# Last attention of a transformer in a new order of work, with named PSUM banks and its first pair begun inside the stage ahead

**Profile.** How to read it: one execution, slowest core, us unless ns; L and a number is a source line. 1 busy time by engine, 2 the same in 40 slices (tenths; PEclk the granted TensorE clock), 3 DMA queues, 4 the chain that set the end, 5 groups by cost and what they waited for, 6 DMA issues and landing times.

```text
span 1182.4 us, 33160 instructions
## 1 busy us (share of the span) xinstructions
PE 1029.9 (87%) x12406; PEld 831.0 (70%) x12406; DVE 787.7 (67%) x1885; ACT 545.1 (46%) x1043; POOL 243.3 (21%) x255
## 2 busy tenths in 40 slices
PE   5679999988999996999899999889998886889857
PEld 5458888866777775788678877667787764567625
DVE  6576677486777776555677577487767686566457
ACT  1224344645556554334465665456565532334233
POOL 4564222122222222321100000000000122333100
PEclk9978999999999998999999999999999997888769
DMA  9200000000000000000000000000000000000001
GB/s 362 121 2 1 0 0 0 1 2 2 1 0 0 0 1 1 2 0 2 1 2 0 0 0 2 2 2 0 0 0 1 1 1 1 1 0 0 1 0 36
DMA packets 5924, 16.20 MB, mean 14 GB/s; under 512 B 729, under 2 KB 4962, under 8 KB 5218
## 3 DMA queue, kind: packets, MB, share of 16 engines
q1 hardware_dynamic: 5858, 15.29, 3.3%
HBM read 14.24 MB, written 1.05 MB: 13 GB/s over the span
## 4 chain that ended last, share of the span: by engine, by line
PE 58%; DVE 14%; issue 14%; DVEq 8%; POOL 3%; ACT 3%; POOLq 1%; ACTq 0%
PE banks L1734 8%; PE banks L1807 5%; PE banks L1779 4%; PE banks L1441 4%; PE banks L909 3%; PE banks L1767 3%; PE banks L1136 3%; PE banks L1356 3%; PE banks L1795 2%; PE banks L1484 2%; PE banks L1558 2%; DVE xn L333 1%; PE banks L899 1%; PE banks L1471 1%; PE banks L2234 1%
## 5 line engine op out<-in xcount | busy, mean ns | idle before, releaser
L355 POOL TENSOR_TENSOR rstd<-var,nhalf 128x2 f32<-128x2 f32 x64 | 44.8, 700 | 329.4 <-DVE var L326 322.0
L1742 ACT ACTIVATE work<-banks 128x512 f32<-128x512 f32 x128 | 74.9, 600 | 70.6 <-PE banks L1734 70.6
L1337 ACT ACTIVATE work<-work 128x1024 f32<-128x1024 f32 x64 | 67.8, 1060 | 49.2 <-DVEq L1333 31.7
L1734 PE MATMUL banks<-xT_all,weights 128*128 (+1 forms) x384 | 86.2, 380 | 2.3 <-ACT work L1856 1.8
L1890 DVE TENSOR_TENSOR work<-banks,neg_mask 128x512 f32<-128x512 f32 x64 | 40.8, 686 | 63.2 <-PE banks L1767 61.5
L1734 PEld LDWEIGHTS banks<-xT_all,weights 128*128 128x128 f32 x384 | 71.5, 190 | 13.7 <-ACT work L1856 2.6
L947 ACT ACTIVATE work<-banks,weights 128x256 f32<-128x256 f32 x128 | 53.6, 472 | 56.8 <-PE banks L899 56.0
L1356 PE MATMUL banks<-ident,work 128*128 128x128 f32 x512 | 69.8, 290 | 10.8 <-DVE work L1347 8.1
L1356 PEld LDWEIGHTS banks<-ident,work 128*128 128x128 f32 x512 | 62.6, 150 | 18.6 <-DVE work L1347 9.2
L1807 PEld LDWEIGHTS banks<-weights,work 128*128 128x128 f32 x512 | 60.0, 196 | 14.8 <-ACT work L1856 14.8
L909 PE MATMUL banks<-weights,work 128*128 128x128 f32 x512 | 63.1, 276 | 4.9 <-DVE work L1027 4.5
(11 more groups left out here) (335 smaller groups left out, 2337.9 us busy)
## 6 DMA issues: line engine op xcount, KB each, us to landing
weights<-wpack SPq DMA_DIRECT2D x1, 5381.5 KB, 31.9
weights<-wpack SPq DMA_DIRECT2D x1, 2060.0 KB, 13.0
weights<-wpack SPq DMA_DIRECT2D x1, 2049.0 KB, 17.4
weights<-wpack SPq DMA_DIRECT2D x1, 1160.5 KB, 19.7
x_all<-x_in SPq DMA_DIRECT2D x2, 512.0 KB, 4.9
ctxT_all<-ctxT_in SPq DMA_DIRECT2D x1, 1024.0 KB, 6.1
out<-x_all SPq DMA_DIRECT2D x8, 128.0 KB, 1.8
rows<-rows_in SPq DMA_DIRECT2D x1, 832.0 KB
```

The source lines that it names most:

```text
L1337: act.activation(sm[:, u, :], sm[:, u, :], ACT.Exp, scale=scale).then_inc(h["exp"].sem, 1)
L1734: ins = pe.matmul(bank(ring.bank(f"qk{c}"))[:, j * PT:(j + 1) * PT], wt[:, 2 * (c % 4) + j, :], cols(src, p), start=True, stop=True)
L1742: act.activation(dst.rearrange("p c t -> p (c t)"), bank(ring.bank(f"qk{c}")), ACT.Copy) \
```

**Timings so far.**

| what | before |
|---|---|
| median of 3 runs | 1184.57 us (1181.39 to 1186.33) |
| profiled execution, its own time | 1184.13 us |
| its span | 1182.4 us |
| busy share of the span: PE, DVE, ACT, POOL | 87%, 67%, 46%, 21% |
| one attention pass, 1072.0 to 1085.4: busy PE, DVE, ACT, POOL | 13.07, 8.83, 5.56, 4.79 |
| granted TensorE clock in that pass | 0.87 |
| start of the attention, 1001.0 to 1016.9: busy PE, and the clock | 9.10, 0.75 |

**Task.**

```python
def _L3_xattn_ref(q, k, v, Wq, bq, Wk, bk, Wv, bv, Wo, bo):
    ...
    Q = (q @ Wq.T + bq).reshape(B, S, H, D).transpose(0, 2, 1, 3)     # H = 16, D = 8, S = 64
    K = (k @ Wk.T + bk).reshape(B, S, H, D).transpose(0, 2, 1, 3)
    V = (v @ Wv.T + bv).reshape(B, S, H, D).transpose(0, 2, 1, 3)
    scores = jnp.einsum('bhqd,bhkd->bhqk', Q, K) / jnp.sqrt(jnp.float32(D))
    ...
    probs = jax.nn.softmax(scores, axis=-1)
    out = jnp.einsum('bhqk,bhkd->bhqd', probs, V)
    out = out.transpose(0, 2, 1, 3).reshape(B, S, E)
    return out @ Wo.T + bo
...
x = x + _L2_ffn_ref(_layernorm(x), L2_ffn_ternary_weight, ...)
x = x + _L3_xattn_ref(_layernorm(x), ctx_1024, ctx_1024, ...)
```

**Change tried.** Banks get fixed names and places. In a pass of the loop TensorE now begins with the heads of p-1, then does the second half's scores of p, the heads turned, the queries and keys of p+1, the first turned probabilities, the output product, the values, then the first half's scores of p+1, and last the second half's turned probabilities. In `heads` the loops over the batch b and the head pair hp change places, so that neighbouring products write different halves of the partitions. VectorE and ScalarE follow that order, and the closing of the former pair (`divided`, the residual) lies between the two softmax halves. Queries, spread keys and first scores of pair 0 move into the end of the ternary stage; the keys of pair 0 are spread there by eight ScalarE activations and not by GpSimd. The diff is cut to its core.

```diff
     def bank_free(self, p, name):
 
         j = self.names.index(name)
+        if self.banks:
+            same = [k for k, n in enumerate(self.names) if self.banks[n] == self.banks[name]]
+            at = same.index(j)
+            return self._emptied(p, same[at - 1], 0 if at else 1)
         if j >= self.ring:
             return self._emptied(p, j - self.ring, 0)
         last = max(k for k in range(len(self.units)) if k % self.ring == j % self.ring)
...
-        att3.one = stage(scores4 + [("qk", "a"), ("p00", "a"), ("p01", "a"), ("v", "v"), ("p10", "a"), ("p11", "a")], 1)
-        att3.body = stage(scores4 + [("o", "v"), ("qk", "a"), ("p00", "a"), ("p01", "a"), ("oT", "a"), ("v", "v"),
-                                   ("p10", "a"), ("p11", "a")], PAIRS - 2)
-        att3.epi = stage(scores4 + [("o", "v"), ("p00", "a"), ("p01", "a"), ("oT", "a"), ("v", "v"), ("p10", "a"),
-                                    ("p11", "a"), ("o_last", "v"), ("oT_last", "a")], 1)
+        banks3 = {"s00": 2, "s01": 3, "s10": 0, "s11": 1, "o": 4, "qk": 5, "p00": 2, "p01": 3, "v": 4, "p10": 0,
+                  "p11": 1, "o_last": 4}
+        queries1, first2, second2 = [("qk", "a")], [("s00", "v"), ("s01", "v")], [("s10", "v"), ("s11", "v")]
+        turned3, turned4 = [("p00", "a"), ("p01", "a"), ("v", "v")], [("p10", "a"), ("p11", "a")]
+        att3.pro = stage(queries1 + first2, 1, banks=banks3)
+        att3.one = stage(second2 + queries1 + turned3 + first2 + turned4, 1, banks=banks3)
+        att3.body = stage([("o", "v")] + second2 + queries1 + turned3 + first2 + turned4, PAIRS - 2, banks=banks3)
...
-        tbank = bank(5)[:, 0:PT].rearrange("p (u d) -> p u d", u=2)
+        tbank = bank(4)[:, 0:PT].rearrange("p (u d) -> p u d", u=2)
...
                 turn_normed(pe, outer_turn(p))
+            att3_queries(pe, att3.pro, 0, 0)
             turn_normed(pe, tern_turn(PAIRS - 3))
             ternary(PAIRS - 2)
             turn_normed(pe, outer_turn(PAIRS - 1))
+            att3_scores(pe, att3.pro, 0, 0, 0)
             turn_normed(pe, tern_turn(PAIRS - 2))
...
+            att3_queries_taken(act, att3.pro, 0)
+            act.drain()
+            for k in range(8):
+                ins = act.activation(kx[:, :, k, :], k3.rearrange("p (c k) -> p c k", c=4), ACT.Copy,
+                                     scale=headmask8[:, k:k + 1])
+            ins.then_inc(h3["spread"].sem, 2)
             store_turned(act, tern_turn(PAIRS - 3), PAIRS - 3)
             store_rounded(PAIRS - 1)
+            act.preload_act_table(ACT.Exp)
             store_turned(act, tern_turn(PAIRS - 2), PAIRS - 2)
...
             last_norm(PAIRS - 2)
+            v.tensor_copy(vx[:, :, 16:18], parity[:, None, :].to_broadcast([P, 32, 2]))
             v.drain().then_inc(inputs_used, 2 * PAIRS)
             clipped(PAIRS - 1)
+            soft_in(v, att3.pro, 0, 0, 0, None, h3)
             ternary_added(PAIRS - 1)
+            soft_in(v, att3.one, 0, 0, 1, None, h3)
             last_norm(PAIRS - 1)
...
+            g.drain().then_inc(staged, 2 * PAIRS)
+            stage_inputs(g, att3, 0)
             take_root_of(g, tern_root(PAIRS - 1), third)
-            g.drain().then_inc(staged, 2 * PAIRS)
...
+        turned_filled = Handoff("l3_turned_filled", 1)
+        turned_taken = Handoff("l3_turned_taken", 1)
+        obank = bank(6)[:, PT:2 * PT]
...
+        def att3_free(ring, i, name):
 
             s = att3
-            for ring in (s.pro, s.one, s.body, s.epi):
-                if eng is nc.tensor:
-
-                    eng.wait_ge(act_emptied, ring.base["a"])
-                    eng.wait_ge(dve_emptied, ring.base["v"])
-                if ring is s.pro:
-                    part(ring, 0, -1, None)
-                elif ring is s.one:
-                    part(ring, 0, 0, 1)
-                elif ring is s.body:
-                    part(ring, 0, 1, None)
-                    with eng.Fori(2, PAIRS - 1) as p:
-                        part(ring, p - 1, p, 2)
-                else:
-                    part(ring, 0, PAIRS - 1, 2)
+            if ring is s.one and name == "qk":
+                return s.pro.emptied(0, "qk")
+            if ring is s.one and name == "v":
+                return ring.emptied(0, "s10")
+            if ring is s.epi and name in ("o", "p00", "p01"):
+                return s.body.emptied(PAIRS - 3, {"o": "v", "p00": "s00", "p01": "s01"}[name])
+            return ring.bank_free(i, name)
+
+        def att3_queries(pe, ring, i, p):
...
+        def att3_scores(pe, ring, i, p, u):
+            pe.wait_ge(*h3["spread"].at(p, u + 1))
+            for half in range(2):
+                settle(pe)
+                pe.wait_ge(*att3_free(ring, i, f"s{u}{half}"))
+            settle(pe)
+            for b in range(2):
...
             def heads(ring, i, p, name):
 
+                settle(pe)
                 pe.wait_ge(*h3["values"].at(p, 1))
                 settle(pe)
-                pe.wait_ge(*ring.bank_free(i, name))
+                pe.wait_ge(*att3_free(ring, i, name))
                 settle(pe)
                 for u in range(2):
-                    for b in range(2):
-                        for hp in range(8):
+                    for hp in range(8):
+                        for b in range(2):
                             a = (8 * u + hp) * 18
                             ins = pe.matmul(bank(ring.bank(name))[b * S:(b + 1) * S, a:a + 18],
                                             pT[:, u, hp, b * S:(b + 1) * S], vx5[:, u, b, hp, :],
                                             start=True, stop=True)
                 ins.then_inc(banks_filled, 1)
 
...
+            def result(p):
                 settle(pe)
-                pe.wait_ge(*ring.bank_free(i, name))
+                pe.wait_ge(*turned_taken.at(p, 1))
                 for u in range(2):
-                    ins = pe.transpose(bank(ring.bank(name))[:, u * P:(u + 1) * P], o3[:, u, :], ident[:])
-                ins.then_inc(banks_filled, 1)
-
-            def result(ring, i, name):
-                pe.wait_ge(*ring.emptied(i, name))
-                for u in range(2):
-                    pe.matmul(ybank[:, u, :], ones[:], rows[0:1, ROWS.index("l3_bo"), :], start=True, stop=False)
+                    bias_row(pe, ybank[:, u, :], "l3_bo")
                     ins = pe.matmul(ybank[:, u, :], o3T[:, u * P:(u + 1) * P], w("l3_wo"), start=False, stop=True)
                 ins.then_inc(y_filled, 1)
 
...
+            def part(ring, i, p, turn):
+                if ring is s.body:
+                    pe.wait_ge(*ring.emptied_before(i, "p11"))
+                elif ring is s.epi:
+                    pe.wait_ge(*s.body.emptied(PAIRS - 3, "p11"))
                 if ring is not s.one:
-                    result(ring, i, "oT")
-                probs_turned(pe, ring, i, p, 1, h3["exp"])
+                    heads(ring, i, p - 1, "o")
+                att3_scores(pe, ring, i, p, 1)
+                if ring is not s.one:
+                    heads_turned(ring, i, "o")
+                if ring is not s.epi:
+                    settle(pe)
+                    att3_queries(pe, ring, i, p + 1)
+                settle(pe)
+                att3_probs_turned(pe, ring, i, p, 0)
+                if ring is not s.one:
+                    result(p - 1)
+                if turn:
+                    settle(pe)
+                    turn_normed(pe, g_of(s, p) - 1)
+                settle(pe)
+                values(ring, i, p)
+                if ring is s.one:
+                    turn_normed(pe, g_of(s, p))
+                settle(pe)
+                if ring is not s.epi:
+                    att3_scores(pe, ring, i, p + 1, 0)
+                    settle(pe)
+                att3_probs_turned(pe, ring, i, p, 1, inputs_used)
                 if ring is s.epi:
                     turn_normed(pe, g_of(s, p))
                     pe.wait_ge(*ring.emptied(i, "p11"))
-                    settle(pe)
                     heads(ring, i, p, "o_last")
-                    heads_turned(ring, i, "oT_last", "o_last")
-                    result(ring, i, "oT_last")
-            steps3(pe, part)
+                    heads_turned(ring, i, "o_last")
+                    result(p)
+
+            part(s.one, 0, 0, False)
+            part(s.body, 0, 1, False)
+            with pe.Fori(2, PAIRS - 1) as p:
+                part(s.body, p - 1, p, True)
+            part(s.epi, 0, PAIRS - 1, True)
...
+        def att3_queries_taken(act, ring, i):
+            act.wait_ge(banks_filled, ring.filled(i, "qk"))
+            bk = bank(ring.bank("qk"))
+            act.activation(q3, bk[:, 0:PT], ACT.Identity, bias=w("l3_qkvb")[:, 0:1])
+            act.activation(k3, bk[:, PT:2 * PT], ACT.Identity, bias=w("l3_qkvb")[:, 1:2]) \
+                .then_inc(act_emptied, 1)
...
             def part(ring, i, p, turn):
-                if ring is s.pro:
-                    queries(ring, i)
```

(216 more changed lines are left out.)

10 lines of the change are left out of this document (3 added, 7 removed).

**Forecast.** The prediction took TensorE to bound the attention's passes. Savings of 6 us in seven passes, 8 at the start and about 2.9 at the end made 17 us: 1184.6 less 17, about 1167 us, range 1156 to 1179.

**Outcome.** The edit saved 1.5% of the run time.

The changed kernel takes 1164.33 us (median of 4 runs, 1162.31 to 1168.32) against 1182.98 us for the kernel before, run beside it (1180.24 to 1186.33). The ratio is 0.9845, with a 95% interval of 0.9806 to 0.9884: faster by 1.5%. The profiled executions have spans of 1163.2 and 1182.4 us.

What follows compares the result with a forecast made beforehand.

Steps and rivals of the forecast that it cites:

- the end: Last heads after the loop, 5.82 us at the low clock: alternating column halves saves about 2.9 us.
- the heads' time: Heads' 64 instructions in each pass: alternating halves brings 51 ns each to 27, 3.29 us to 1.7, 1.6 us less.
- the limit of a pass: Attention's passes: TensorE, busy 13.07 us of 13.4, is the limit; only less TensorE time shortens a pass.
- the start's gain: Pair 0's queries, spread, first scores and softmax half lie under the ternary tail: 8 us saved.
- the passes: Seven attention passes: shorter heads less the new wait leave about 0.8 us a pass, 6 us in all.
- The new wait ahead of the heads: In each pass, heads directly follow the second turned probabilities; ScalarE's copies end 0.76 us late, formerly covered by scores.
- over 3 us of TensorE work ahead of each softmax half: Order of the passes: this much TensorE work ahead of each softmax half and each spread hides them.
- The way to the other side: Alternation gives nothing, waits add 1.5 us a pass, a delayed ternary tail eats the start's gain: about 1192 us; slower 0.06.

**Why the prediction was right, and which of its steps were wrong.**

The prediction was 1167 us, by a sum of 17 us; the kernel takes 1164.33, 18.65 us less than before. Direction and total are right. Of the steps, the end was right in kind, the heads' time nearly so; the limit of a pass was wrong, and the start's gain did not come. That the total is so close is in good part luck: the passes and the end gave about 5 us more than forecast and the start 5.4 us less, and 3.0 us of the difference between the two profiled executions lie ahead of the changed code, where both do the same work.

**The main cause of the gain.** It is the new order and the exchanged loops together, in the attention's six passes (85.11 to 75.45 us) and behind them (15.13 to 10.85 us). Neither does it alone: with only the loops exchanged the kernel took 1191.36 us, 7 more than the 1184.32 beside it; with everything but that exchange 1177.95, 6 less than the same 1184.32; with both 1164.33, against 1182.98. Two things are at work. At the full clock a loop pass falls from about 13.4 to 12.7 us (13.0 with the long heads in the new order), and the one that closes the loop from 15.76 us (at 0.81) to 11.08 (at 1.00), which alone is 4.7 of the 9.7 us. In the old order the closing pass took 15.76 us with the long heads and with the short ones. And less of the passes lies at 1.2 GHz: 7 us of the profiled execution against 20 before, 29 with the order alone and 39 with the loops alone.

**"In a pass TensorE is the limit": wrong.** This was read from a pass with TensorE busy 13.07 of 13.4 us, at a granted clock of 0.87. The pass at a clock of 1.00 was as long, 13.29 us, with 11.50 busy. What bound it was a chain that went from the scores through both softmax halves on VectorE, the division, the turned heads, the values, the output product and the second turned probabilities back to the scores; the heads' product ran beside VectorE's part of it. The proof is the old order with exchanged loops and six products that nobody reads put into the wait for the division: heads of 2.05 us instead of 3.29, and loop passes of still 13.21 to 13.40 us at a clock of 1.00. (That kernel took 1175.68 us against 1182.15 beside it; with its passes at the full clock it gains, but through the clock.) The new order is what lets TensorE's shorter heads count.

**The heads' time: right in kind, 0.35 us too hopeful.** The heads are the 64 instructions that multiply turned probabilities and values. Products that alternate between the two column halves were put at 1.7 us for 64 instructions by a row of another attention with four quadrants; they take 2.05 us, 32 ns each instead of 51. The Trainium skill, "TensorEngine Tiling (Array Packing)", section "Tiling Modes", says that different tiles can run their weight loads and products in parallel; the trace agrees, with a factor of 1.6 for two tiles and not 2.

**The new wait ahead of the heads: foreseen, larger, and first for another reason.** In the new order the heads come right behind the second half's turned probabilities. The wait was put at 0.76 us for ScalarE's copies. It is 1.23 to 1.43 us, for the values on VectorE. With VectorE's stall taken away it is 1.23 us, for ScalarE's copies.

**The passes: 6 us forecast, 9.7 measured in six.** The sum, 0.8 us in each of seven passes, counted neither the change of chain nor the clock. About two thirds of what the passes gave is more than the 0.65 us that each of five loop passes gains at the full clock.

**The start: 8 us forecast, 2.6 measured.** The forecast was that pair 0's queries, spread keys, first scores and softmax half, done under the end of the ternary stage, save 8 us. The stretch to the first output product fell from 28.14 to 24.67 us and the ternary tail ahead of it grew by 0.92. Even the 2.6 us are not the early start's: with pair 0's start put back behind the ternary stage the kernel took 1165.72 us, 18.6 less than the 1184.32 beside it, as the changed kernel's 18.65, and tail and start together took 41.76 us against 41.59 with the early start and 44.14 before. What gave the other 2.4 us stays open. The tail's growth need not be the early start's price either: in two other kernels with the same early start it took 15.96 and 15.97 us, at a clock of 0.77 against 0.64. The step that failed is the one that took VectorE's work to go on undisturbed. The last pair's normalisation met GpSimd's key spread of the next pair: two instructions of 0.34 us took 3.90 us together, TensorE stood still for 2.44 us, and the granted clock over the start was 0.63. In the kernel with everything but the exchanged loops the same two instructions took 3.53 us, TensorE waited 2.96 us for them, and the clock was 0.68. With that normalisation moved ahead of the softmax half, and the residual's bias addition out of the spread as well, the start takes 16.91 us at a clock of 0.92, 8.8 us less than with the late start (25.67), where the normalisation met no spread. So the early start can give what was forecast, and the collision, with the low clock that came with it, took nearly all of it.

**The same collision in the passes.** VectorE's addition of the bias to the stream (both inputs in SBUF) takes 1.80 us instead of 0.42 in the passes of the loop. The order before had its values product ahead of the residual, and this addition came at least 0.9 us after GpSimd's spread was done. The forecast took over 3 us of TensorE work ahead of each softmax half to be enough to hide it. But the late addition puts back the softmax half behind it, and with it the division: in a pass at the full clock TensorE waits 0.87 us for that, though the heads are done 1.0 us before the division begins. The kernel with both steps moved takes 1152.10 us, 32.2 less than the 1184.32 beside it, where the changed kernel is 18.65 less. The Trainium skill, "SBUF — State Buffer", section "Who interferes with whom", says that a VectorE instruction with two SBUF inputs contends with a GpSimd instruction that reads SBUF, that `tensor_scalar` can too, and that the later one blocks fully. The trace agrees: the addition ends 0.28 us after GpSimd's instruction, and the residual sum just ahead of it, with one input in PSUM, keeps its 0.42 us. At the start of the attention the records of the two engines begin within 0.05 us of each other, so which one came first is not shown there.

**The end: 2.9 us forecast, 4.3 measured.** The last heads fell from 5.82 to 2.05 us. The exchange alone gives 2.2 us there (12.93 instead of 15.13 at a clock of 0.50); the rest comes with the clock, which in the changed kernel is still full when the last heads run. In the new order with the long heads it was not, and the stretch took 16.26 us.

**The way to the other side** (nothing from the alternation, 1.5 us more in each pass, 1192 us) did not come. Its number came close to that of the exchanged loops alone, for another reason: the clock.

What stays open: why the clock falls in some passes and not in others. In the kernel with exchanged loops alone it falls after the 2.23 us wait of TensorE, while the changed kernel has two waits in each pass, 1.23 and 0.87 us, and keeps 1.00 in four passes of six. The order alone has a shorter total wait than that and still more time at 1.2 GHz. The runs don't separate the part of the order's gain that comes through the clock from the part that comes through the chain, beyond the passes at a clock of 1.00. The unread products were tried only together with the exchanged loops in the old order, so what they would give in the kernel before or in the changed kernel is not known.

**What to carry to other kernels.**

Read the bound of a stage from a pass at the full clock: a high busy share at a lowered clock is what a waiting TensorE looks like too (13.05 busy of 13.38 at 0.87, 11.50 of 13.29 at 1.00). Work saved on an engine that then waits can cost time, so shorten the chain first and the engine's work second. When an order is changed, look which VectorE instructions with all inputs in SBUF now fall beside long GpSimd instructions; here moving two of them was worth 12 to 14 us, beside 18.65 for the whole change.

**What the runs showed of the hardware.**

- A stalled VectorE instruction waits for the end of GpSimd's running instruction, not for the last in its queue: in the start, two normalisations took 1.94 and 2.04 us, one beside each of two spreads of 1.9 us. Even a `tensor_scalar` on 128x2 elements stalls: in the kernel with the moved steps the variance step takes 0.66 us where it takes 0.17 without GpSimd, and ends as the spread does. The statistics on 128x128 elements of SBUF (one input) keep their time, 0.49 us for two, beside a running spread.
- In the kernel with the exchanged loops alone TensorE's instructions ran at 1.2 GHz soon after an idle time of 2.23 us. With 36 unread products (12 instructions a pass) in that idle time five passes stayed at a clock of 1.00, and the kernel went from 7.0 us above the kernel before to 6.5 us below it.
- Alternating the column half shortens 128x64 products of 18 columns from 51 to 32 ns an instruction.
